# Moving the bf16 parts of the row maxima and some scaling of x from VectorE to GpSimd, with a new hand-written order

## The chip, the cores and the metric

One Trainium2 chip, all 8 cores, each on 8 of the 64 batches with no exchange between cores. The metric is the time of one execution on the slowest core, in microseconds (us).

## The reference, cut to what matters

Cross-attention over channels, then a feed-forward block with block-scaled quantisation. B, CH, T are 64, 64, 256; 8 heads of 8 channels; FF is 1024.

```
# attention: q from layernorm(x), k and v from ctx, all by 64x64 weights over the channels
q, k = rope(q, 4), rope(k, 4)
scores = einsum('bhqd,bhkd->bhqk', q, k) / sqrt(8)         # 256 x 256 for each of 64 heads of a core
x = x + proj(Wo, bo, softmax(scores) @ v)
# feed-forward: each last-axis block of 32 gets a power-of-two scale
h = layernorm(x)
amax = max(abs(block)); scale = 2 ** (floor(log2(amax)) - 2)
q_act(h) = round_and_clip(h / scale) * scale               # small float grid, clip at 7.5
inter = silu(q_act(h) @ q_w(w_gate).T) * (q_act(h) @ q_w(w_up).T)
x = x + q_act(inter) @ q_w(w_down).T
```

## The kernel before

A core's 8 batches go as 4 pairs (p = 0 to 3; a pair's 2 x 64 channels fill 128 partitions). A pair has two batches, so there are 8 batches n = 2p + b, and each has 8 steps of `scores`, `max`, `scores_t` and `exp` (64 each, numbered through).

For a batch, `scores` (L548) multiplies stacked bf16 parts of q and k into PSUM, and `head_max` on VectorE (L866) takes minus the maximum of each query row into `nm`. When 8 are there, `cut_max` splits the fp32 maxima into three bf16 parts in four dependent steps (high; rest = maximum - high; middle; low = rest - middle; L876 and L884, 128x16 each). `turn_max` (TensorE, L609) transposes them, `evacuate_max` (ScalarE, L738) copies them out, and `load_max` (SP's DMA queue, L486) writes them as three more rows under the q stack. `scores_t` (L562) then computes the transposed scores with the maximum already subtracted, `exp` (ScalarE, L720) follows, and `pv` (L574) multiplies with v. So the maxima of a batch have to be finished before its first `scores_t`.

After both batches of a pair come `turn_out`, `invert`, `divide`, `turn_back`, `project_out` and `residual` (attention's output), a layer norm (`ln2_*`, `normalise_x2` on GpSimd), and the quantisation of x: `x_amax`, `x_power` (its exponent bits), `x_inverse`, `x_scaled` (xn2 times inverse, L958), `x_round` (clip into fp8, L963), `x_quantise` (times power, L969), all on VectorE. `turn_xq` transposes, `gate_up` multiplies, and the same quantisation runs on the inner activations (`inner_scale`, `inner_quantise`; on GpSimd except for the last two of 8).

The weights come in 6 chunks (`load_weights`, 512 KB each) and pass through VectorE (`w_amax` L1047, `w_power`, `w_inverse`, `w_add` L402, `w_round` L1065 and L1068), ScalarE (`w_anchor`) and GpSimd (`w_scaled` L1198, `w_subtract` L1207, `w_quant` L1212). `rope`, `rest` and `low` on GpSimd make the parts of q and k of pairs 1 to 3; they go to a scratch in DRAM (`parts_out`) and come back as stacks (`stacks`); pair 0's first tiles are loaded directly.

The order of each engine's work is written out by hand: the table `AT` gives every piece of every stage a step number, and each engine goes through the steps in order and within a step through its stages. An engine never passes a piece whose semaphore is not there yet. The numbers are an order and no times.

Of the kernel before, what the change touches and what calls it, by code (L numbers as in the profile page):

```python
# [18 lines left out]
ALU = mybir.AluOpType  # L19
ACT = mybir.ActivationFunctionType  # L20
AX = mybir.AxisListType
# [56 lines left out]
    "store": (269, 298, 309, 312),  # L78
    "scores_t": (
# [3 lines left out]
    ),  # L83
    "scores": (
# [3 lines left out]
    ),  # L88
    "pv": (
        83, 85, 87, 92, 100, 103, 111, 112, 132, 133, 140, 147, 152, 159, 162, 166, 177, 183, 192, 195, 206, 207, 217,  # L90
        219, 224, 226, 234, 239, 250, 252, 253, 255,
    ),
    "project_qk": (5, 7, 13, 17, 23, 24, 57, 64),
    "project_v": (8, 9, 137, 169),
    "turn_max": (49, 74, 94, 122, 146, 163, 194, 218),
    "turn_out": (120, 173, 229, 259),
    "turn_back": (141, 184, 238, 269),
    "project_out": (158, 204, 241, 271),
    "turn_xq": (199, 232, 270, 287),
# [20 lines left out]
    "evacuate_weights": (119, 130, 179, 191, 252, 259),  # L120
    "max": (
# [3 lines left out]
    ),  # L125
# [62 lines left out]
def xattn_ffn(nc, x, ctx, w_attn, tables, w_gate, w_up, w_down, out, scratch):  # L188
# [4 lines left out]
    with ExitStack() as stack:  # L193
# [209 lines left out]


# [123 lines left out]
        def _(pe):  # L528
# [106 lines left out]
            def turn_xq(p):  # L635
                pe.wait_ge(s_xq, p + 1)
# [212 lines left out]
        def _(dve):  # L849
# [20 lines left out]
            def nm_as_bf16(b, name):  # L870

                return nm[:, b, NM.index(name), :].bitcast(BF16)[:, 1::2]

            def nm_round(b, name, to):

                return nc.vector.tensor_reduce(nm_as_bf16(b, to),  # L876
# [436 lines left out]
```

## Time and profile before

| | us |
|---|---|
| median of 3 runs | 140.71 (140.53 to 141.39) |
| the profiled execution | 141.56 |
| its span on core 7, the slowest (all: 138.4 to 139.5) | 139.5 |
| busy: TensorE | 106.1 (76%) |
| busy: VectorE | 115.6 (83%) |
| busy: ScalarE | 81.2 (58%) |
| busy: GpSimd | 79.7 (57%) |

All rows are of core 7 in one profiled execution. The span runs from the first to the last instruction, and the execution's time contains about 2 us around it. A busy share is a mean over stages with different limits, so each stretch has to be read by itself.

### The profile page before, as it was taken

The numbers are of one execution on the slowest core, as the hardware profiler recorded it, in microseconds if no ns is written. First come the engines' busy times: TensorE is split into PE (matmuls) and PEld (weight loads), VectorE is DVE, ScalarE is ACT, GpSimd is POOL, SyncE is SP. The second block draws the span as 40 slices with busy tenths as digits, with TensorE's granted clock in tenths as the row PEclk, the third lists the DMA queues.
The fourth block names the chain that finished last, engine by engine and source line by source line (L and its number), as shares of the span: only waits on it lengthen the run. The fifth ranks groups of instructions, "written<-read, shape, count | busy, mean of one in ns | idle before, by whom it ended". The sixth has DMA issues, their size and how long they took to land.

```text
span 139.5 us, 2267 instructions; the slowest of 8 cores (138.4 to 139.5 us)
## 1 busy us (share of the span) xinstructions
PE 106.1 (76%) x704; PEld 52.7 (38%) x704; DVE 115.6 (83%) x265; ACT 81.2 (58%) x154; POOL 79.7 (57%) x73
## 2 busy tenths in 40 slices
PE   0096758254796799999899999999999849487542
PEld 0074535011263332346454356333545524143330
DVE  5607999699899887799999999999969775998921
ACT  4024633910489474969887898889799722423130
POOL 7501189969997809856749654344378175345000
PEclk9999757755558658999999999999999995956855
DMA  5788955469365503019330300000000010001011
GB/s 99 159 276 184 281 192 89 83 143 296 84 197 99 137 16 99 4 37 217 93 113 6 113 8 0 0 4 7 4 2 5 0 38 0 0 0 38 0 40 38
DMA packets 13075, 11.15 MB, mean 80 GB/s; under 512 B 1531, under 2 KB 11387, under 8 KB 13063
## 3 DMA queue, kind: packets, MB, share of 16 engines
q1 hardware_dynamic: 12023, 10.61, 29.3%
q10 hardware_dynamic: 1040, 0.40, 1.7%
q8 instruction: 5, 0.08, 0.3%
q14 instruction: 7, 0.06, 0.1%
HBM read 7.21 MB, written 2.88 MB: 72 GB/s over the span
## 4 chain that ended last, share of the span: by engine, by line
PE 41%; DVE 32%; ACT 11%; issue 7%; SPq 3%; DMA 2%; POOL 1%; ACTq 0%; DVEq 0%
DVE nm L866 12%; PE ps L574 8%; PE ps L548 7%; PE ps L562 7%; PE ps L650 5%; PE ps L668 4%; ACT probs L720 4%; PE ps L590 3%; DVE q_stack L1071 3%; DVE w_am L1047 2%; ACT iq_t L756 2%; DMA x_in<-in_x 2%; SPq L437 2%; DVE w_inv L1057 2%; PE ps L633 1%
## 5 line engine op out<-in xcount | busy, mean ns | idle before, releaser
L866 DVE TENSOR_REDUCE nm<-ps 128x2 f32<-128x512 f32 x64 | 41.8, 681 | 3.6 <-PE ps L548 3.3
L720 ACT ACTIVATE probs<-ps 128x512 f32<-128x512 f32 x64 | 35.6, 604 | 7.6 <-PE ps L562 7.3
L548 PE MATMUL ps<-k_stack,q_stack 96*128 96x256 bf16 x128 | 26.9, 312 | 7.8 <-DVE nm L866 7.2
L562 PE MATMUL ps<-q_stack,k_stack 99*128 99x512 bf16 x64 | 23.4, 404 | 1.0 <-ACT probs L720 0.8
L574 PE MATMUL ps<-probs,v_sb 128*32 128x256 f32 x256 | 20.3, 404 | 0.0
L1207 POOL TENSOR_TENSOR w_r<-w_raw,w_anchor 128x1024 bf16<-128x1024 f32 x6 | 12.8, 2131 | 12.6 <-DVE w_raw L402 12.6
L548 PEld LDWEIGHTS ps<-k_stack,q_stack 96*128 96x128 bf16 x128 | 10.1, 102 | 23.8 <-DVE nm L866 11.9
L590 PE MATMUL ps<-xn,w_attn_sb 128*128 128x256 f32 x16 | 8.4, 626 | 10.7 <-POOL xn L1151 10.7
L1212 POOL TENSOR_TENSOR w_q<-w_r,w_pow 128x1024 bf16<-128x1024 bf16 x6 | 11.6, 1929 | 4.8 <-DVE w_r L1068 4.8
L408 POOL TENSOR_TENSOR y<-inter,inv 128x512 f32<-128x512 f32 x6 | 6.7, 1116 | 11.2 <-DVE inv L998 11.2
L1198 POOL TENSOR_TENSOR w_raw<-w_raw,w_inv 128x1024 f32<-128x1024 f32 x6 | 11.5, 1910 | 0.9 <-DVE w_inv L1057 0.8
L562 PEld LDWEIGHTS ps<-q_stack,k_stack 99*128 99x128 bf16 x64 | 6.2, 101 | 9.7 <-ACT probs L720 5.3
L783 ACT CAST parts_sb<-qk 128x768 bf16<-128x768 f32 (+1 forms) x8 | 5.8, 775 | 6.4 <-POOL qk L1181 4.6
L1146 POOL TENSOR_TENSOR rstd<-var,minus_half 128x1 f32<-128x1 f32 x4 | 2.7, 673 | 11.8 <-DVE var L861 11.8
L590 PEld LDWEIGHTS ps<-xn,w_attn_sb 128*128 128x128 f32 x16 | 4.4, 305 | 12.5 <-issue 7.5
L574 PEld LDWEIGHTS ps<-probs,v_sb 128*32 128x32 f32 x256 | 5.6, 110 | 7.7 <-issue 6.5
L756 ACT COPY iq_t<-ps 128x512 bf16<-128x512 bf16 x8 | 4.7, 591 | 6.5 <-PE ps L659 6.5
L797 ACT ACTIVATE tanh_sb<-ps 128x512 f32<-128x512 f32 x8 | 4.9, 611 | 6.2 <-PE ps L650 6.2
L590 PE MATMUL ps<-c_in,w_attn_sb 128*128 128x256 f32 x16 | 7.8, 587 | 0.0
L402 DVE TENSOR_TENSOR w_raw<-w_raw,w_anchor 128x1024 f32<-128x1024 f32 x6 | 7.3, 1216 | 0.0
L766 ACT ACTIVATE qk_raw<-ps,tables_sb 128x256 f32<-128x256 f32 x8 | 3.3, 469 | 6.8 <-PE ps L590 6.8
L1047 DVE TENSOR_REDUCE w_am<-w_raw 128x32 f32<-128x1024 f32 x6 | 7.2, 1208 | 0.0
(96 smaller groups left out, 209.0 us busy)
## 6 DMA issues: line engine op xcount, KB each, us to landing
parts_scratch<-parts_sb SPq DMA_DIRECT2D x12, 192.0 KB, 3.8
q_stack<-parts_scratch SPq DMA_DIRECT2D x12, 96.0 KB
k_stack<-parts_scratch SPq DMA_DIRECT2D x6, 192.0 KB
w_raw<-in_w_gate SPq DMA_DIRECT2D x2, 512.0 KB, 7.3
w_raw<-in_w_up SPq DMA_DIRECT2D x2, 512.0 KB, 8.9
w_raw<-in_w_down SPq DMA_DIRECT2D x2, 512.0 KB, 7.3
x_in<-in_x SPq DMA_DIRECT2D x4, 128.0 KB, 3.6
c_in<-in_ctx SPq DMA_DIRECT2D x4, 128.0 KB, 5.1
```

What stands on the lines that cost most here:

```text
L402: ops.tensor_tensor(y, y, w_anchor[:, c % 2, :], ALU.add).then_inc(done, 1)
L548: mm = nc.tensor.matmul(ps[:, S_BANK + hh, qt * T:(qt + 1) * T], q_stack[0:STACK_ROWS, slot, hh, tile, qt * P:(qt + 1) * P], k_stack[0:STA ...
L562: nc.tensor.matmul(ps[:, T_BANK + kt, :], k_stack[0:SHIFT_ROWS, slot, tile, kt * P:(kt + 1) * P], q_stack[0:SHIFT_ROWS, slot, :, tile, :], ...
L574: mm = nc.tensor.matmul(ps[32 * j:32 * j + 32, O_BANK, g * T:(g + 1) * T], v_sb[:, p % 2, kt, 8 * b + 4 * g + j, :], probs[:, quad % 2, j ...
L590: nc.tensor.matmul(ps[:, M0 + i // 2, (i % 2) * T:(i % 2 + 1) * T], w_qk[:, i, :], src, start=True, stop=True).then_inc(s_qkp, 1)
L720: nc.scalar.activation(probs[:, (n // 4) % 2, (n // 2) % 2, n % 2, :], ps[:, T_BANK + n % 2, :], ACT.Exp, scale=HD ** -0.5).then_inc(s_exp, 1)
L756: nc.scalar.copy(iq_t[:, n, :], m2_bf[:, 0:HALF]).then_inc(s_iqe, 1)
L866: nc.vector.tensor_reduce(nm[:, b, NM.index("maximum"), at:at + NQ], ps[:, S_BANK + n % 2, :].rearrange("p (q k) -> p q k", q=NQ), AX.X, A ...
L1047: nc.vector.tensor_reduce(chunk(w_am, c, SCALES), blocks(chunk(w_raw, c)), AX.X, ALU.max, apply_absolute_value=True).then_inc(s_wam, 1)
L1198: nc.gpsimd.tensor_tensor(blocks(chunk(w_raw, c)), blocks(chunk(w_raw, c)), spread(chunk(w_inv, c, SCALES), SCALES), ALU.mult).then_inc(s_ ...
L1207: nc.gpsimd.tensor_tensor(w_r[:, c % 2, :], chunk(w_raw, c), w_anchor[:, c % 2, :], ALU.subtract).then_inc(s_wr, 1)
L1212: nc.gpsimd.tensor_tensor(blocks(chunk(w_q, c)), blocks(w_r[:, c % 2, :]), spread(chunk(w_pow, c, SCALES), SCALES), ALU.mult).then_inc(s_w ...
```

## The change

1. `cut_max` moves from VectorE to GpSimd. The two roundings become `tensor_copy`, the two subtractions `tensor_tensor` (on VectorE all four were `tensor_reduce`). `head_max` now waits, at the first maximum of a batch, until the rest of an earlier batch has been taken.
2. `x_scaled` and `x_quantise` of pairs 0 to 2 (`POOL_X`) move to GpSimd. Pair 3's stay on VectorE, on semaphores of their own. `x_power` and `x_round` also wait for the previous `x_quantise`.
3. The table `AT` is new throughout, with 298 steps instead of 313. All of x and ctx is loaded ahead of weight chunk 2; chunks 3 and 4 are loaded behind the first tiles of batch 0; the first `scores_t` stand ahead of pair 3's projection; the last `w_add` and two `w_round` stand behind the last maximum.

The table cut to the stages that the text speaks of:

```diff
...
-    "load_weights": (3, 4, 6, 7, 35),
-    "load_inputs": (2, 5, 27, 46),
-    "parts_out": (40, 67, 112),
-    "stacks": (22, 28, 52, 57, 85, 107, 133, 157),
-    "load_max": (51, 77, 97, 126, 152, 166, 197, 221),
+    "load_weights": (3, 8, 29, 30, 48),
+    "load_inputs": (4, 5, 6, 7),
+    "parts_out": (40, 65, 107),
+    "stacks": (23, 31, 50, 54, 82, 96, 126, 148),
+    "load_max": (47, 64, 92, 118, 136, 159, 191, 206),
...
-    "project_qk": (5, 7, 13, 17, 23, 24, 57, 64),
-    "turn_max": (49, 74, 94, 122, 146, 163, 194, 218),
-    "turn_back": (141, 184, 238, 269),
-    "turn_xq": (199, 232, 270, 287),
+    "project_qk": (6, 8, 14, 19, 25, 28, 55, 60),
+    "turn_max": (46, 62, 90, 112, 134, 157, 189, 203),
+    "turn_back": (130, 178, 224, 254),
+    "turn_xq": (193, 220, 255, 272),
...
     "cut_max": (
-        43, 44, 46, 48, 59, 60, 61, 65, 89, 90, 91, 92, 106, 111, 112, 113, 131, 137, 138, 141, 156, 157, 158, 160,
-        180, 181, 187, 189, 208, 212, 215, 216,
+        41, 43, 44, 45, 55, 57, 58, 60, 79, 85, 87, 88, 107, 108, 109, 110, 122, 126, 127, 128, 141, 142, 143, 146,
+        168, 183, 184, 186, 193, 194, 195, 198,
     ),
-    "ln1_stats": (0, 9, 18, 31),
-    "x_scaled": (195, 226, 260, 283),
-    "x_round": (196, 228, 261, 284),
-    "x_quantise": (198, 230, 263, 286),
+    "ln1_stats": (0, 10, 17, 23),
+    "x_scaled": (179, 215, 250, 267),
+    "x_round": (183, 216, 252, 269),
+    "x_quantise": (185, 217, 254, 270),
...
-    "w_add": (45, 85, 116, 142, 173, 202),
-    "w_round": (40, 64, 69, 108, 109, 133, 140, 161, 169, 186, 197, 241),
-    "w_scaled": (27, 47, 58, 99, 127, 135),
-    "w_amax": (12, 22, 23, 27, 62, 66),
+    "w_add": (42, 60, 122, 143, 179, 195),
+    "w_round": (40, 56, 58, 87, 114, 141, 142, 160, 169, 193, 194, 223),
+    "w_scaled": (30, 35, 80, 111, 116, 136),
+    "w_amax": (13, 24, 29, 41, 54, 77),
...
-STEPS = 313
+STEPS = 298
+POOL_X = (0, 1, 2)
```

In the old order the 64 `scores_t` begin at steps 62, 63, 67, `max[7]`, `max[15]` and `max[63]` stand at 42, 58 and 206, and `exp[56]` and `exp[63]` at 235 and 251. In the new one these are 53, 54, 57; 39, 53 and 191; 219 and 237. The new and moved code:

```diff
+        def x_scale(eng, ops, done, p):
+            eng.wait_ge(s_inv1, p + 1)
+            wait(eng, s_r1, p)
+            ops.tensor_tensor(blocks(y1[:, :]), blocks(xn2[:, :]), spread(inv1[:, :], 8), ALU.mult).then_inc(done, 1)
+
+        def x_quantise(eng, ops, done, p):
+            eng.wait_ge(s_r1, p + 1)
+            wait(eng, s_xqt, p)
+            ops.tensor_tensor(blocks(xq[:, :]), blocks(r1[:, :]), spread(pow1[:, :], 8), ALU.mult).then_inc(done, 1)
...
             def head_max(n):
                 b, at = (n // 8) % 2, NQ * (TILES * (n % 2) + (n % 8) // 2)
                 dve.wait_ge(s_s, n + 1)
+                if n % 8 == 0:
+                    wait(dve, s_nmr, n // 8 - 1)
...
+            def nm_round(b, name, to):
+
+                return nc.gpsimd.tensor_copy(nm_as_bf16(b, to), nm[:, b, NM.index(name), :])
+
+            def nm_subtract(b, first, second, to):
+
+                return nc.gpsimd.tensor_tensor(to, nm[:, b, NM.index(first), :], nm[:, b, NM.index(second), :],
+                                               ALU.subtract)
+
+            def cut_max(p, b, stage):
+
+                n = 2 * p + b
+                if stage == 0:
+                    pool.wait_ge(s_max, 8 * n + 8)
+                    wait(pool, s_nmt, n - 1)
...
```

On GpSimd `cut_max` stands within a step behind `rope` and ahead of `rest`; `x_scaled` and `x_quantise` stand behind `normalise_x2` and ahead of `inner_scale`.

## Rows read from the trace of the kernel before

**Rows 1.** Busy time of each engine in stretches; x is the count of instructions.

```profile
core 7: us, PE busy (x) PEld busy (x) DVE busy (x) ACT busy (x) POOL busy (x), PEclk, DMA share, GB/s
23.20:93.00 69.80, 59.20 (x421) 26.66 (x423) 64.73 (x138) 50.88 (x95) 48.75 (x33) 0.83 0.35 89
26.00:46.00 20.00, 12.68 (x43) 5.54 (x44) 19.28 (x40) 10.31 (x19) 17.87 (x15) 0.58 0.63 154
46.00:70.00 24.00, 22.82 (x180) 9.97 (x181) 21.39 (x44) 17.86 (x32) 15.54 (x10) 0.86 0.32 82
70.00:107.50 37.50, 37.24 (x324) 17.54 (x327) 35.05 (x93) 32.82 (x67) 21.69 (x17) 1.00 0.08 24
```

**Rows 2.** Waits: us in total, times, longest.

```profile
POOL w_r L1207 <- DVE w_raw L402: 12.6, 5, 4.3
PEld ps L548 <- DVE nm L866: 11.9, 25, 1.9
...
PE ps L548 <- DVE nm L866: 7.2, 9, 1.9
```

**Rows 3.** VectorE by line and shape: busy, mean ns, idle before.

```profile
L866 DVE TENSOR_REDUCE nm<-ps 128x2 f32<-128x512 f32 x64 | 41.8, 681 | 3.6 <-PE ps L548 3.3
...
L969 DVE TENSOR_TENSOR xq<-r,pow 128x256 bf16<-128x256 fp8e4 x4 | 1.7, 423 | 0.0
```

**Rows 4.** VectorE in order of time: start, us, instruction.

```profile
25.71 0.43 DVE L852 BATCH_NORM_STATS2 bn<-x_in 128x6 f32<-128x256 f32 x1 [1.20 <-DMA x_in<-in_x]
...
27.11 1.13 DVE L1057 TENSOR_SCALAR w_inv<-w_pow 128x32 int32<-128x32 int32 x1
...
32.22 1.21 DVE L402 TENSOR_TENSOR w_raw<-w_raw,w_anchor 128x1024 f32<-128x1024 f32 x1
...
36.62 1.29 DVE L866 TENSOR_REDUCE nm<-ps 128x2 f32<-128x512 f32 x2 [0.17 <-PE ps L548]
...
70.27 0.17 DVE L876 TENSOR_REDUCE nm<-nm 128x16 bf16<-128x16 f32 x1
70.36 0.68 DVE L866 TENSOR_REDUCE nm<-ps 128x2 f32<-128x512 f32 x1
...
92.41 0.68 DVE L866 TENSOR_REDUCE nm<-ps 128x2 f32<-128x512 f32 x1
...
110.69 0.42 DVE L969 TENSOR_TENSOR xq<-r,pow 128x256 bf16<-128x256 fp8e4 x1
```

**Rows 5.** GpSimd: by line and shape, then in order of time.

```profile
L408 POOL TENSOR_TENSOR y<-inter,inv 128x512 f32<-128x512 f32 x6 | 6.7, 1116 | 11.2 <-DVE inv L998 11.2
...
L1222 POOL CAST ident<-ident_f 128x128 bf16<-128x128 f32 x1 | 0.3, 289 | 0.1
...
L1216 POOL MEMSET minus_half<- 128x1 f32 x1 | 0.1, 98 | 0.0
...
27.11 1.09 POOL L1174 TENSOR_TENSOR qk_sin<-qk_rot,tables_sb 128x512 f32<-128x512 f32 x1
...
32.30 1.56 POOL L1151 TENSOR_SCALAR xn<-x_in,minus_mean,rstd 128x256 f32<-128x256 f32 x1
```

**Rows 6.** SP's queue, then how long weight loads took to land.

```profile
22.75 0.68 SPq L448 DMA_DIRECT2D x_in<-in_x  x1
...
29.40 3.64 SPq L464 DMA_DIRECT2D parts_scratch<-parts_sb  x4
...
34.90 0.83 SPq L486 DMA_DIRECT2D q_stack<-nm_t  x1
...
DMA to landing us min/median/max: 5.3/8.0/9.3
```

**Rows 7.** TensorE: the first shifted scores in order of time.

```profile
40.07 1.06 PE L562 MATMUL ps<-q_stack,k_stack 99*128 99x512 bf16 x2
```

**Rows 8.** ScalarE in order of time.

```profile
101.11 1.09 ACT L720 ACTIVATE probs<-ps 128x512 f32<-128x512 f32 x2
...
114.55 0.37 ACT L751 COPY xq_t<-ps 128x256 bf16<-128x256 bf16 x1 [0.45 <-PE ps L639]
```

More of the change, by code:

```diff
@@ new lines @@
+    "ln2_moments": (167, 203, 236, 259),
+    "ln2_scales": (168, 204, 237, 260),
+    "x_amax": (174, 208, 244, 263),
+    "x_scaled": (179, 215, 250, 267),
+    "x_round": (183, 216, 252, 269),
+    "x_quantise": (185, 217, 254, 270),
+    "silu": (199, 207, 228, 241, 261, 272, 278, 285),
+    "inner": (205, 210, 232, 243, 262, 273, 279, 287),
+    "inter_amax": (211, 215, 235, 245, 266, 274, 280, 289),
+    "inner_scale": (222, 235, 244, 252, 272, 277, 286, 294),
+    "inter_round": (225, 238, 247, 255, 275, 283, 288, 295),
@@ new lines @@
+    "inner_quantise": (227, 239, 255, 256, 279, 284, 291, 296),
+    "finish": (254, 281, 293, 297),
+    "w_add": (42, 60, 122, 143, 179, 195),
+    "w_round": (40, 56, 58, 87, 114, 141, 142, 160, 169, 193, 194, 223),
+    "w_anchor": (36, 54, 112, 139, 150, 155),
+    "normalise_x": (3, 14, 24, 42),
+    "rest": (33, 56, 89),
+    "low": (38, 61, 103),
+    "normalise_x2": (171, 207, 243, 262),
+    "w_scaled": (30, 35, 80, 111, 116, 136),
+    "w_subtract": (51, 63, 129, 147, 187, 199),
+    "w_quant": (93, 98, 154, 162, 208, 229),
@@ L635, in turn_xq @@
             def turn_xq(p):
-                pe.wait_ge(s_xq, p + 1)
+                wait_x(pe, s_xq, s_xq_v, p)
                 take(M2, frees=(s_xqe, p + 1))
@@ L868, in head_max @@
                                         AX.X, ALU.max, negate=True).then_inc(s_max, 1)
[L870 to L876, printed above, removed]
-                                               nm[:, b, NM.index(name), :].rearrange("p (h one) -> p h one", one=1),
-                                               AX.X, ALU.max)
-            def nm_subtract(b, first, second, to):
-                at, end = NM.index(first), NM.index(second)
-                pair = nm[:, b, at:end + 1:end - at, :].rearrange("p two h -> p h two")
-                return nc.vector.tensor_reduce(to, pair, AX.X, ALU.subtract)
-            def cut_max(p, b, stage):
-                n = 2 * p + b
-                if stage == 0:
-                    dve.wait_ge(s_max, 8 * n + 8)
-                    wait(dve, s_nmt, n - 1)
-                    if n == 0:
-                        dve.wait_ge(s_zero, 3)
-                    nm_round(b, "maximum", "high").then_inc(s_nmh, 1)
-                elif stage == 1:
-                    dve.wait_ge(s_nmh, n + 1)
-                    nm_subtract(b, "maximum", "high", nm[:, b, NM.index("rest"), :]).then_inc(s_nmr, 1)
-                elif stage == 2:
-                    dve.wait_ge(s_nmr, n + 1)
-                    nm_round(b, "rest", "middle").then_inc(s_nmm, 1)
-                else:
-                    dve.wait_ge(s_nmm, n + 1)
-                    nm_subtract(b, "rest", "middle", nm_as_bf16(b, "low")).then_inc(s_nml, 1)
             def heads_turned():
@@ L1074, in _ @@
                     head_max(n)
-                for i in due(step, "cut_max"):
-                    cut_max(i // 8, (i // 4) % 2, i % 4)
                 for i in due(step, "first_rotation"):
@@ L1103, in _ @@
                 for p in due(step, "x_scaled"):
-                    x_scaled(p)
+                    if p not in POOL_X:
+                        x_scale(dve, nc.vector, s_y1_v, p)
                 for p in due(step, "x_round"):
@@ L1107, in _ @@
                 for p in due(step, "x_quantise"):
-                    x_quantise(p)
+                    if p not in POOL_X:
+                        x_quantise(dve, nc.vector, s_xq_v, p)
                 for i in due(step, "silu"):
@@ L1194, in cut_low, with nm_as_bf16 @@
                                         ALU.subtract).then_inc(s_low[p], 1)
+            def nm_as_bf16(b, name):
+                return nm[:, b, NM.index(name), :].bitcast(BF16)[:, 1::2]
+            def nm_round(b, name, to):
[8 more added lines that the diff above has]
+                    wait(pool, s_nmt, n - 1)
+                    if n == 0:
+                        pool.wait_ge(s_zero, 3)
+                    nm_round(b, "maximum", "high").then_inc(s_nmh, 1)
+                elif stage == 1:
+                    pool.wait_ge(s_nmh, n + 1)
+                    nm_subtract(b, "maximum", "high", nm[:, b, NM.index("rest"), :]).then_inc(s_nmr, 1)
+                elif stage == 2:
+                    pool.wait_ge(s_nmr, n + 1)
+                    nm_round(b, "rest", "middle").then_inc(s_nmm, 1)
+                else:
+                    pool.wait_ge(s_nmm, n + 1)
+                    nm_subtract(b, "rest", "middle", nm_as_bf16(b, "low")).then_inc(s_nml, 1)
             def weight_scaled(c):
@@ L1234, in _ @@
                     rope(1 + i // 3, i % 3)
+                for i in due(step, "cut_max"):
+                    cut_max(i // 8, (i // 4) % 2, i % 4)
                 for i in due(step, "rest"):
@@ L1240, in _ @@
                     normalise_x2(p)
+                for p in due(step, "x_scaled"):
+                    if p in POOL_X:
+                        x_scale(pool, nc.gpsimd, s_y1, p)
+                for p in due(step, "x_quantise"):
+                    if p in POOL_X:
+                        x_quantise(pool, nc.gpsimd, s_xq, p)
                 for i in due(step, "inner_scale"):
```

113 lines of the change are left out of this document (48 added, 65 removed), and 24 rows, old and new, of the table AT.

## The prediction

> **What bounds the kernel now.** I read the views in this order. First the cores: they end within 1.1 us of each other, so core 7's profile stands for all. Its span is 139.5 us and its execution took 141.56 us, so 2.1 us lie around the span; that execution is 0.85 us above the median of the runs shown (140.71). I work out the change of the span and take it off the median.
>
> Then the windows [rows 1]. From 23.2 us (the first head maximum) to 93.0 us (the last) VectorE is busy 64.7 of 69.8 us. From 70.0 to 107.5 us TensorE (37.2 of 37.5) and VectorE (35.1) are full and ScalarE is close (32.8). From 107.5 us on nobody is full, and only the last pair's chain of dependent steps counts. GpSimd is the slack engine: 48.8 of 69.8 us.
>
> So there are three stretches. A: 23 to about 46 us, paced by VectorE; TensorE waits for head maxima, 19.1 us in all, most of it this early [rows 2]. B: 46 to 107.5 us, VectorE full, TensorE filling up. C: the tail, 32.0 us between the last exponential and the end.
>
> **The change on VectorE, up to the last head maximum.** What leaves that stretch:
> - Cutting. Of 32 steps 28 stand ahead of the last maximum. One takes 0.17 us, but instructions overlap by 0.08: the cut begins at 70.27 and the maximum behind it at 70.36 [rows 4]. So a cut costs 0.09 us between others and 0.17 us where the next step waits for it. I take 0.13: 28 x 0.13 = 3.6 us (2.5 to 4.8).
> - Scaling and re-multiplying x of pair 0: 0.42 us for the one [rows 3] and the same for the other, 0.8 us. Pairs 1 and 2 follow the last maximum, where VectorE has gaps.
> - The order now puts one weight add (L402: 1.21 us [rows 4] less the overlap, 1.1) and two weight clamps (L1068, net 0.35 each) behind the last maximum: 1.8 us.
> - x of pair 3 is loaded only at 22.75 us, behind the first tiles [rows 6]; VectorE stands 1.20 us for it [rows 4], and its statistics (0.9 us with the small steps) lie between maxima. All inputs are now loaded up front and the statistics run ahead of the first maximum: 2.1 us.
> - Against it, the fourth weight amax (L1047, as long as the add) moves behind the first maximum: 1.1 us added.
> Sum: 3.6 + 0.8 + 1.8 + 2.1 - 1.1 = 7.2 us less VectorE work ahead of the last maximum (8.4 with cuts at 0.17). That is the most stretches A and B give.
>
> **What is late next, stretch A.** The first shifted scores (L562, scores_t) start at 40.07 us [rows 7], behind a query and key projection of pair 3. In the new order scores_t[0] and [1] stand right behind scores[15] and ahead of that projection. scores[15] waits for maximum 13, which ends at 37.9 us [rows 4]. From it I take 2.1 (x of pair 3) and 0.5 (four cuts) and add 1.1 (the amax): 36.4 us. The scores follow at once, so scores_t[0] starts near 36.6 us, 3.5 us earlier. Its shift rows must be there: the first batch's cut ends on VectorE at 34.2 us; on GpSimd it stands behind low part 1, with about the same work ahead of that as before, and ends near 31 us. SP issues load_max[0] then right behind parts_out[0], at 33.1 us instead of 34.90 [rows 6]; with 0.8 us of issue and an estimated 2 us to land it is there at 35.9. So the maxima set the start: -3.5 us. It may be -4.9, if the 1.4 us that small VectorE steps lose here to GpSimd (below) go too, and -1.5 if the new load order costs 2 us: chunks 3 and 4 now go out behind the first tiles and ahead of the second batch's. The amax of chunk 3 is due at about 29 us; weights take 5.3 to 9.3 us to land, which from 22.75 us gives 28.1 to 32.0 [rows 6]. I take 0.5 us as likely and set it against the small gain.
>
> **Stretch B.** From 46 to 70 us TensorE shows 22.8 of 24 us busy [rows 1], but the ends of matmuls are modelled and its granted clock is 0.86 there, so it is not yet at its peak. VectorE's work there shrinks by 9 cuts (1.2 us) and the collisions named below (0.5 us): -1.7 us. From 70 us on TensorE has the full clock and no gap, and ScalarE is 88% busy; there less VectorE work buys nothing. That is why I don't take the whole 7.2: the other 2.0 us turn into VectorE waiting for scores. Sum for the last exponential: -3.5 - 1.7 = -5.2 us.
>
> **Stretch C.** Pair 3 stays on VectorE with its order. For pair 2 scaling and re-multiplying go to GpSimd, where 128x512 takes 1116 ns [rows 5], so 128x256 some 0.56 us against 0.42, plus a hop of about 0.2 us each: +0.7 us on its chain. The cover is the turn of xq of pair 2, which stands behind turn_back[3]: xq is ready at 111.1 us and its turned copy starts only at 114.55 us [rows 4, 8]. If that cover is gone, the tail grows: x_scaled[2] and x_quantise[2] stand around inner_scale[3] (1.1 us), so by 0 to 1 us. I take 0.
>
> **GpSimd's side.** No row shows its cut. Nearest: a memset of 128x1 (98 ns) below, a cast of 128x128 (289 ns) above [rows 5]; 512 elements at 1116 ns leave little for 16, so I take 0.15 us. With a hop of 0.2 us three times, four steps make 1.2 us against 0.7 on VectorE. All 32 and the six x steps (3.4 us) put 8 to 13 us on an engine that is idle for 60. The cuts have cover too: maximum 63 ends at 93.0 us, but exponential 56, the first that needs its batch, starts at 101.11 [rows 4, 8], 8 us behind, while cut, turn, copy and load need about 4 (34.2 to 37.7 us for the first batch).
>
> The two engines collide: an inverse took 1.13 us at 27.11 where it takes 0.17, while GpSimd's qk_sin ran from 27.11, and GpSimd's xn took 1.56 us from 32.30 where it takes 0.55, until VectorE's 1.21 us add from 32.22 had ended [rows 4, 5]. By these rows the price is small: six adds of 1.2 us cover 7.3 of 139.5 us, so one or two of the 38 new GpSimd instructions meet one, for 1 us each, on the slack engine; and each of them can hold up a small VectorE step by no more than its own 0.15 to 0.56 us, some 1 us in all. I leave it in the range. The Trainium skill ("SBUF — State Buffer", Who interferes with whom) speaks against the change here: a tensor_reduce never contends, whereas a GpSimd instruction and a VectorE one with two SBUF inputs exclude each other for a whole instruction. The two rows agree with the second half.
>
> **Rivals.**
> 1. The cuts were hidden anyway, and TensorE with ScalarE is the bound from the first exponential on. Then only the load order counts, -1.5 to -3 us: 138.4 us. For it: 37.2 of 37.5 us after 70. Against: no exponential can start ahead of its batch's maxima, and those are VectorE's.
> 2. The weights' new place eats the start: chunk 3 lands at 31 to 32 us, the tiles of batch 1 queue behind 1 MB, and chunk 5 stands ahead of batch 2's stack. 2 + 1 + 1 us of the 5.2 are given back: -1.2 us, 139.5 us, within 1%. For it: the DMA engines' share of 0.63 from 26 to 46 us [rows 1].
> 3. Slower: GpSimd's queue becomes the pace of the exponentials. Its cuts stand in order among 1.9 us weight steps (batch 2: between cuts 8 and 9) and, for batch 6, behind x_scaled[0] and x_quantise[0], which wait for VectorE's inverse and clamp. It decides from 4 us of delay on, the lag of 8 less the chain of 4; beyond it each late batch stops TensorE and ScalarE, which can't catch up after 70 us. Four batches 2 us over the cover cost 8 us: -5.2 + 8 = +2.8, 143.5 us. For it: GpSimd 17.9 of 20 us busy from 26 to 46 us [rows 1]. Against: 12.6 us of its idle time is spent waiting for VectorE's adds [rows 2].
>
> **How the numbers follow.** Forecast 140.7 - 5.2 = 135.5 us, chance 0.62, its own range 132.3 (all 8.4 us come through) to 137.5. Rival 1 has 0.13, rival 2 0.12, rival 3 0.13. A measurement of this kernel tells about 1% from no change. Faster by over 1%: forecast and rival 1, 0.75; within 1%: rival 2, 0.12; slower: rival 3, 0.13. High end of the range: the start at -1.5 and nothing in B, 139.2.
>
> **What would show it.** Right: the first L562 near 36.6 us, the last L866 near 86 to 88, the last exponential near 102, the tail still 32 us, VectorE's idle before L866 up from 3.6 us [rows 3] to about 6, cut rows on GpSimd near 0.15 us. Wrong: TensorE's turn of the maxima (L609) waiting for GpSimd (rival 3); VectorE idle before an amax on a DMA (rival 2); the last L866 far earlier but not the last L720 (rival 1). TensorE's clock could break all of it: it is 0.58 from 26 to 46 us, with 12.7 of 20 us busy [rows 1], and a change there moves every score.

## The result and the profile after

The changed kernel takes 136.35 us (median of 4 runs, 135.82 to 137.09), the kernel before 140.9 beside it: ratio 0.968 [0.961, 0.974], faster by 4.5 us. The forecast was 135.5 us. The profiled execution took 137.09 us, 1.8 us more than its longest span.

The first view, the spans of the cores, says something that the time alone doesn't. In the profiled execution they end 3.0 us apart, where they were within 1.1 (in the other three 1.4 to 2.6 apart, with another core last each time):

```profile
core 0: 133.7 us, clock 0.863
core 1: 135.3 us, clock 0.877
...
core 7: 132.3 us, clock 0.868
```

Core 1 sets the time and has all rows below unless another core is named. To compare kernels without the luck of one core, I took four marks on all 8 cores of each profiled execution (start of the first `scores_t`, end of the last head maximum, end of the last exponential, and from there to the end) and their medians, in us. The right columns are of experiments that are told below.

| kernel | first scores_t (range) | last max | last exp | tail | ratio of times to before |
|---|---|---|---|---|---|
| before | 39.5 (39.4-40.1) | 92.8 | 107.2 | 31.5 | 1 |
| changed | 37.0 (36.1-38.7) | 85.4 | 101.7 | 31.4 | 0.968 |
| new order alone | 39.4 (37.9-40.9) | 94.2 | 111.7 | 32.2 | 1.053 |
| new order, x moved, cuts not | 38.4 (38.0-41.1) | 91.6 | 107.8 | 31.3 | 1.025 |
| new order, cuts moved, x not | 37.0 (36.1-37.8) | 86.9 | 103.9 | 32.9 | 0.999 |
| the same, subtract behind xq | 37.3 (36.1-38.6) | 85.9 | 102.2 | 32.5 | 0.978 |
| old order, cuts moved | 41.6 (41.4-41.7) | 92.0 | 106.5 | 31.8 | 1.001 |
| old order, cuts and x moved | 41.7 (41.5-42.4) | 92.4 | 107.0 | 32.8 | 1.006 |
| old order, inputs up front | 39.1 (39.0-39.5) | 92.3 | 106.7 | 31.3 | 0.998 |
| changed, each cut twice | 37.8 (36.6-38.5) | 89.2 | 106.6 | 31.4 | 0.998 |
| changed, weights behind tiles | 38.2 (37.0-39.0) | 87.6 | 103.9 | 31.6 | 0.978 |
| changed, weights up front | 36.5 (36.1-36.8) | 85.2 | 101.5 | 31.3 | 0.958 |
| the same, quant behind x | 36.4 (36.1-36.8) | 85.0 | 102.5 | 31.4 | 0.968 |
| weights up front, amax later | 36.3 (35.9-36.4) | 86.2 | 102.5 | 31.4 | 0.971 |

On the median core the last maximum ends 7.4 us earlier, the last exponential 5.5, and the tail is the same.

By stretch, as [rows 1]:

```profile
core 1: us, PE busy (x) PEld busy (x) DVE busy (x) ACT busy (x) POOL busy (x), PEclk, DMA share, GB/s
23.60:87.70 64.10, 53.97 (x412) 26.38 (x410) 57.31 (x103) 49.01 (x91) 56.58 (x61) 0.87 0.43 108
26.00:46.00 20.00, 12.93 (x46) 6.04 (x45) 16.27 (x26) 9.35 (x19) 17.82 (x20) 0.57 0.61 166
46.00:70.00 24.00, 22.46 (x201) 10.99 (x204) 22.18 (x41) 21.57 (x41) 22.69 (x25) 1.00 0.50 117
```

VectorE has 7.4 us less work up to the last maximum (64.7 to 57.3), while GpSimd goes from 48.8 of 69.8 us to 56.6 of 64.1: from 46 to 70 us it is busy for 22.7 of 24.

TensorE changed too: from 46 to 70 us its mean granted clock is 1.00 where it was 0.86 [rows 1]. In the kernel before, the clock falls to its lower level (1.2 GHz) once more for 6.9 us, on all 8 cores, from 46.0 to 48.0 us on; on core 7 TensorE had just waited 1.23 us for a maximum. In the changed kernel the clock rises at 39.3 to 44.0 us and stays at its upper level (2.4 GHz) on all cores until behind the last exponential. Core 7 before, then after, in the columns above:

```profile
46.30:53.20 6.90, 6.54 (x34) 2.23 (x33) 5.99 (x11) 4.34 (x7) 2.64 (x3) 0.51 0.26 67
46.30:53.20 6.90, 5.77 (x54) 2.53 (x57) 6.71 (x12) 6.54 (x13) 6.76 (x8) 1.00 0.36 97
```

All of the gain at the last exponential is made by the end of that stretch. On the median core the first exponential ends 2.1 us earlier; from its end to that of the ninth it takes 8.7 us instead of 12.4, and from there to the last 54.1 instead of 53.8.

GpSimd's groups show its load from the other side (busy, mean ns, idle before), VectorE's below them:

```profile
L1217 POOL TENSOR_TENSOR w_r<-w_raw,w_anchor 128x1024 bf16<-128x1024 f32 x6 | 12.8, 2125 | 0.0
L1180 POOL CAST nm<-nm 128x16 bf16<-128x16 f32 x16 | 6.9, 434 | 2.8 <-DVE nm L888 2.1
L1184 POOL TENSOR_TENSOR nm<-nm 128x16 bf16<-128x16 f32 x8 | 3.8, 473 | 0.6
L1184 POOL TENSOR_TENSOR nm<-nm 128x16 f32<-128x16 f32 x8 | 2.0, 255 | 0.3
...
L888 DVE TENSOR_REDUCE nm<-ps 128x2 f32<-128x512 f32 x64 | 40.9, 683 | 7.0 <-PE ps L568 6.7
L1035 DVE TENSOR_SCALAR w_inv<-w_pow 128x32 int32<-128x32 int32 x6 | 1.8, 338 | 0.0
```

The weight subtract waited 12.6 us for VectorE's adds [rows 2]; now it never waits. The cuts cost 12.7 us on GpSimd. An undisturbed step takes 0.20 to 0.22 us and the mean is 0.40, above all because five of the 32 take 1.14 to 1.22. In order of time, GpSimd and then VectorE:

```profile
32.70 0.20 POOL L1180 CAST nm<-nm 128x16 bf16<-128x16 f32 x1
32.98 1.22 POOL L1184 TENSOR_TENSOR nm<-nm 128x16 bf16<-128x16 f32 x1
```

```profile
31.78 1.21 DVE L1025 TENSOR_REDUCE w_am<-w_raw 128x32 f32<-128x1024 f32 x1
32.91 1.22 DVE L405 TENSOR_TENSOR w_raw<-w_raw,w_anchor 128x1024 f32<-128x1024 f32 x1
```

The cut at 32.98 us ends with the add that began at 32.91; the cut at 32.70 runs beside a reduction of the same length and isn't touched. The Trainium skill ("SBUF — State Buffer", Who interferes with whom) says both: a tensor_reduce never contends, and of two instructions that do, the later one is blocked for all of the other. The rows agree, 0.20 beside 1.22 us. (Of the prediction's two rows only the second shows two SBUF inputs; the inverse has one tensor as input and was blocked as well.)

The start of stretch A on core 1 and on core 7 (TensorE; in brackets the idle time before, and what ended it):

```profile
29.59 1.03 PE L568 MATMUL ps<-k_stack,q_stack 96*128 96x256 bf16 x4 [3.04 <-DMA k_stack<-parts_sb]
31.83 1.03 PE L568 MATMUL ps<-k_stack,q_stack 96*128 96x256 bf16 x4 [1.20 <-DMA k_stack<-parts_sb]
...
38.70 0.63 PE L582 MATMUL ps<-q_stack,k_stack 99*128 99x512 bf16 x1
```

```profile
29.13 1.03 PE L568 MATMUL ps<-k_stack,q_stack 96*128 96x256 bf16 x4 [1.54 <-DMA k_stack<-parts_sb]
...
36.15 1.06 PE L582 MATMUL ps<-q_stack,k_stack 99*128 99x512 bf16 x2
```

This is where the cores of the profiled execution part: core 1 waits 4.2 us for the second batch's tiles, core 7 1.5, and the first `scores_t` [rows 7] follows at 38.70 or 36.15 us. SP's queue on core 1 shows what is in flight (start, us of issuing):

```profile
22.58 0.57 SPq L477 DMA_DIRECT2D w_raw<-in_w_up  x1
23.20 0.51 SPq L477 DMA_DIRECT2D w_raw<-in_w_down  x1
23.87 1.69 SPq L457 DMA_DIRECT2D q_stack<-parts_sb  x2
```

### The profile page after: what moved, and what is told of

The parts are those of the page before. It is cut to its first block, busy times and chain, and to the rows that moved or that the text cites. A ratio compares the mean times of both kernels' runs of the same rounds, so it can differ in the third digit from the quotient of the medians.

```text
span 135.3 us, 2282 instructions; the slowest of 8 cores (132.3 to 135.3 us)
## 1 busy us (share of the span) xinstructions
PE 104.1 (77%) x704; PEld 54.2 (40%) x704; DVE 109.8 (81%) x227; ACT 81.3 (60%) x154; POOL 94.5 (70%) x111
## 4 chain that ended last, share of the span: by engine, by line
PE 43%; DVE 24%; POOL 9%; issue 8%; ACT 7%; DMA 5%; ACTq 3%; DVEq 0%; POOLq 0%
DVE nm L888 10%; PE ps L610 8%; PE ps L594 8%; PE ps L568 7%; PE ps L582 6%; PE ps L670 5%; DMA k_stack<-parts_sb 5%; PE ps L688 3%; DVE q_stack L1049 3%; ACTq L457 2%; ACT probs L740 2%; ACT iq_t L776 2%; DVE w_am L1025 2%; PE ps L639 2%; POOL y L411 2%
## 5 line engine op out<-in xcount | busy, mean ns | idle before, releaser
L888 DVE TENSOR_REDUCE nm<-ps 128x2 f32<-128x512 f32 x64 | 40.9, 683 | 7.0 <-PE ps L568 6.7
L740 ACT ACTIVATE probs<-ps 128x512 f32<-128x512 f32 x64 | 36.1, 598 | 4.4 <-PE ps L582 2.9
L568 PE MATMUL ps<-k_stack,q_stack 96*128 96x256 bf16 x128 | 25.7, 299 | 7.6 <-DMA k_stack<-parts_sb 4.2
L582 PE MATMUL ps<-q_stack,k_stack 99*128 99x512 bf16 x64 | 22.8, 399 | 0.8 <-ACT probs L740 0.7
L594 PE MATMUL ps<-probs,v_sb 128*32 128x256 f32 x256 | 18.0, 386 | 0.0
L594 PEld LDWEIGHTS ps<-probs,v_sb 128*32 128x32 f32 x256 | 6.3, 108 | 6.9 <-issue 3.7
L1180 POOL CAST nm<-nm 128x16 bf16<-128x16 f32 x16 | 6.9, 434 | 2.8 <-DVE nm L888 2.1
L610 PE MATMUL ps<-c_in,w_attn_sb 128*128 128x256 f32 x16 | 8.5, 633 | 0.0
L434 POOL TENSOR_TENSOR iq<-r,pow 128x512 bf16<-128x512 fp8e4 x6 | 6.4, 1074 | 2.2 <-DVE r L983 2.2
L688 PE MATMUL ps<-down_t,iq_t 128*128 128x256 bf16 x32 | 6.3, 361 | 1.7 <-ACT iq_t L776 1.5
```

The costliest lines, as they stand in the source:

```text
L568: mm = nc.tensor.matmul(ps[:, S_BANK + hh, qt * T:(qt + 1) * T], q_stack[0:STACK_ROWS, slot, hh, tile, qt * P:(qt + 1) * P], k_stack[0:STA ...
L582: nc.tensor.matmul(ps[:, T_BANK + kt, :], k_stack[0:SHIFT_ROWS, slot, tile, kt * P:(kt + 1) * P], q_stack[0:SHIFT_ROWS, slot, :, tile, :], ...
L594: mm = nc.tensor.matmul(ps[32 * j:32 * j + 32, O_BANK, g * T:(g + 1) * T], v_sb[:, p % 2, kt, 8 * b + 4 * g + j, :], probs[:, quad % 2, j ...
L610: nc.tensor.matmul(ps[:, M0 + i // 2, (i % 2) * T:(i % 2 + 1) * T], w_qk[:, i, :], src, start=True, stop=True).then_inc(s_qkp, 1)
L688: mm = nc.tensor.matmul(m2_half, iq_t[:, i // 4, (i % 4) * P:(i % 4 + 1) * P], down_t[:, i, :], start=(i == 0), stop=(i == 7))
L740: nc.scalar.activation(probs[:, (n // 4) % 2, (n // 2) % 2, n % 2, :], ps[:, T_BANK + n % 2, :], ACT.Exp, scale=HD ** -0.5).then_inc(s_exp, 1)
```

## Experiments

All ratios are to the kernel before, timed beside each.

**Order and engines apart.** Which of the three parts pays? First the order without the moves (the code of before with the whole new table of its 298 steps):

```diff
-STEPS = 313
+STEPS = 298
```

> The kernel before with the new table of steps alone; cuts and the scaling and re-multiplying of x stay on VectorE. If the engines matter (my prediction's sum: 3.6 us of cuts and 0.8 us of x ahead of the last maximum, of which 2 us were slack), it lies 2.4 to 4.4 us above the changed kernel: 139 us, last head maximum near 91 us. If the new order does it all (the cuts were hidden): within 0.7 us of the changed kernel's 136.35 us.

148.58 us, 1.053 [1.048, 1.058]: 7 us slower, not 2.8 us faster as the prediction's terms for the order give. VectorE and GpSimd in order of time:

```profile
64.50 1.98 DVE L1057 TENSOR_SCALAR w_inv<-w_pow 128x32 int32<-128x32 int32 x2
...
91.83 1.67 DVE L969 TENSOR_TENSOR xq<-r,pow 128x256 bf16<-128x256 fp8e4 x1
```

```profile
64.52 3.79 POOL L1198 TENSOR_TENSOR w_raw<-w_raw,w_inv 128x1024 f32<-128x1024 f32 x2 [3.94 <-DVE w_inv L1057]
...
91.03 2.19 POOL L1207 TENSOR_TENSOR w_r<-w_raw,w_anchor 128x1024 bf16<-128x1024 f32 x1 [3.65 <-DVE w_raw L402]
```

An inverse releases GpSimd's `w_scaled`, which starts at once, and VectorE's next two inverses, 0.17 us each as a rule, take 1.98; `xq` of pair 0 takes 1.67 instead of 0.42 us beside a subtract. TensorE then waits 1.87 us for the next maximum, and its clock falls to 1.2 GHz for 3.4 us (95.4 to 98.8). It falls on all 8 cores, on two of them for 6.8 us. VectorE's groups:

```profile
L402 DVE TENSOR_TENSOR w_raw<-w_raw,w_anchor 128x1024 f32<-128x1024 f32 x6 | 8.0, 1340 | 0.0
...
L1057 DVE TENSOR_SCALAR w_inv<-w_pow 128x32 int32<-128x32 int32 x6 | 4.5, 778 | 0.0
L1068 DVE TENSOR_SCALAR w_r<-w_r 128x1024 bf16<-128x1024 bf16 x6 | 4.0, 674 | 0.0
...
L969 DVE TENSOR_TENSOR xq<-r,pow 128x256 bf16<-128x256 fp8e4 x4 | 3.5, 864 | 0.1
```

Against the changed kernel (7.3, 1.8, 3.3 and, at 0.42 each, 1.7 us) that is 5.9 us of blocking on VectorE.

The same can be summed over all of VectorE's instructions up to the last maximum. An instruction counts as blocked by the time that it is longer than the fastest twentieth of its kind in all the traces here, where that is over 0.1 us. On the median core these sums are, in us,

| | blocked, VectorE | last max |
|---|---|---|
| before | 3.8 | 92.8 |
| changed | 3.5 | 85.4 |
| new order alone | 8.8 | 94.2 |
| new order, x moved, cuts not | 7.5 | 91.6 |
| new order, cuts moved, x not | 4.9 | 86.9 |
| changed, each cut twice | 5.7 | 89.2 |

and on GpSimd 2.0 us before and 6.0 in the changed kernel. New order alone has 5.0 us more blocking than before and by the prediction's terms 2.8 us less work: 2.2 us later, where 1.4 were measured.

Then the moves without the order. Cuts alone, in the old table (`POOL_X = ()`):

> The old order with only the cuts moved to GpSimd. If VectorE's load counts by itself: 2 to 3.5 us below the kernel before, 138 us. If GpSimd's queue, in an order not made for it, holds the cuts back (a cut step took 0.20 us undisturbed and 0.43 on average in the changed kernel, on a queue full of 1.9 us weight steps): no gain or slower, 140.5 to 143 us, with TensorE's turn of the maxima waiting for GpSimd.

141.35 us, 1.001 [0.998, 1.004]. GpSimd, and VectorE's maxima:

```profile
31.43 1.19 POOL L1177 CAST nm<-nm 128x16 bf16<-128x16 f32 x1
...
33.56 1.91 POOL L1205 TENSOR_TENSOR w_raw<-w_raw,w_inv 128x1024 f32<-128x1024 f32 x1
35.43 0.22 POOL L1181 TENSOR_TENSOR nm<-nm 128x16 bf16<-128x16 f32 x1
```

```profile
L885 DVE TENSOR_REDUCE nm<-ps 128x2 f32<-128x512 f32 x64 | 41.4, 682 | 8.7 <-PE ps L565 8.5
```

In the kernel before, VectorE's last cut of that batch stands at (core 7)

```profile
34.03 0.18 DVE L884 TENSOR_REDUCE nm<-nm 128x16 bf16<-128x32 f32 x1
```

In the old order the first batch's last cut on GpSimd stands behind a weight step and ends 1.4 us later than that, and the first `scores_t` starts 2.1 us later. VectorE has its 3.6 us, and waits longer for scores (8.7 us instead of 3.6 [rows 3]). The result is a balance. TensorE's clock doesn't fall a second time on any core, and from the first to the ninth exponential it takes 8.7 us instead of 12.4; after the late start and 1.1 us lost behind the ninth, 0.8 us of that is left at the last exponential, and the tail is 0.3 us longer.

Both moves, in the old table:

> Old order, both the cuts and x of pairs 0 to 2 on GpSimd. With the old order, moving the cuts alone gave 1.0009; in the new order moving x gave 3% and moving the cuts 5.7%. Theory A (order and place only pay together, since in the old order TensorE and ScalarE, not VectorE, end last behind the maxima): ratio 0.990 to 1.003. Theory B (x's steps are what costs on VectorE, whatever the order): ratio 0.97 to 0.98.

141.95 us, 1.006 [1.003, 1.009], just over the range of the first theory: in the old order the moves buy nothing in all.

The load order by itself (before, with `"load_inputs": (2, 5, 5, 5)`):

> The kernel before, with one change: x and ctx of pairs 2 and 3 are loaded at step 5, up front, instead of at steps 27 and 46. The prediction gave this part 1.2 us (VectorE's stall for x of pair 3) of the 2.1 it put in the sum. Theory A (the stall was on the path): the stall is gone, first scores_t 1.2 us earlier, ratio 0.990 to 0.993. Theory B (the weights or tiles then land later by as much, or VectorE only waits for scores instead): stall gone, ratio 0.997 to 1.005.

140.76 us, 0.998 [0.996, 1.000]. The stall of 1.2 us is gone; first `scores_t` and last exponential come 0.4 to 0.5 us earlier. A third of that term came through.

In the new table, x on GpSimd and the cuts on VectorE:

> The changed kernel with the cuts back on VectorE as tensor_reduce; scaling and re-multiplying of x stay on GpSimd. The new order alone gave 148.6 us, 12.2 us above the changed kernel. If the cuts are what the new order can't carry on VectorE: 144 to 148 us. If it is the x steps (their place between cuts of batch 6, and a two-input VectorE step that waits for GpSimd): under 139 us.

144.64 us, 1.025 [1.022, 1.028]; in the profiled execution the slowest core ends 2.3 us behind the median one (141.7 and 139.5), which the marks in the table don't show. The cuts' move is worth 5.7% here, and the last maximum 6.2 us, where the cuts' move alone was worth nothing in the old table. The inverse's mean is 779 ns, 2.6 us in all more than in the changed kernel, and by the sums above VectorE has 4.0 us more blocking up to the last maximum: more than the 3.6 us of work that the cuts are.

Cuts on GpSimd, x all on VectorE (`POOL_X = ()`):

> The changed kernel with the x steps of pairs 0 to 2 back on VectorE, cuts on GpSimd. By my sum these steps are 0.8 us ahead of the last maximum and nothing on the tail: 136.4 to 137.2 us. If GpSimd's queue behind the last maximum is a chain by itself (the changed kernel's chain runs through it for 9% of the span), relieving it is worth 1 us: 135.4 us.

141.15 us, 0.999 [0.996, 1.001]: moving x is worth 3%, where the prediction had 0.8 us. One instruction explains much of it. VectorE, GpSimd and TensorE on core 2 (on all 8 `xq` takes 1.76 or 1.77):

```profile
82.93 1.77 DVE L416 TENSOR_TENSOR xq<-r,pow 128x256 bf16<-128x256 fp8e4 x1
```

```profile
82.28 2.13 POOL L1214 TENSOR_TENSOR w_r<-w_raw,w_anchor 128x1024 bf16<-128x1024 f32 x1 [2.88 <-DVE w_raw L405]
```

```profile
85.35 0.39 PE L565 MATMUL ps<-k_stack,q_stack 96*128 96x256 bf16 x2 [1.83 <-DVE nm L885]
```

TensorE waits some 1.8 us for the next maximum on every core. On four of them (0, 1, 3 and 4) its clock then falls to 1.2 GHz for 3.4 us, and these have spans of 137.3 to 138.3 us; on the other four it doesn't, and they have 135.2 to 136.4. Core 0, where it falls, and core 2 in the same stretch:

```profile
85.90:89.30 3.40, 3.40 (x23) 1.05 (x21) 2.85 (x5) 1.89 (x5) 2.16 (x5) 0.50 0.04 8
85.90:89.30 3.40, 3.01 (x28) 1.50 (x29) 3.09 (x5) 2.58 (x6) 1.92 (x4) 1.00 0.02 4
```

**Is it the collision?** The same kernel, with that subtract held back until `xq` of pair 0 is made. No work is taken away:

```diff
             def weight_subtract(c):
...
                 wait(pool, s_wq, c - 1)
+                if c == 4:
+                    pool.wait_ge(s_xq, 1)
```

> New order, cuts on GpSimd, all of x on VectorE, and GpSimd's subtract of weight chunk 4 now waits until VectorE has made xq of pair 0. With x all on VectorE the ratio to the kernel before was 0.9985; there VectorE's xq of pair 0 took 1.76 us instead of 0.42 while that subtract ran (2.12 us from 83.09). Theory A (that collision is a large part of the 3% which x on VectorE costs): xq of pair 0 is back to 0.42 us, the last head maximum ends 1.3 us earlier and the ratio falls by 0.007 to 0.012, to about 0.988. Theory B (the 1.7 us of work in x's steps and their place between maxima cost, not the collision): ratio stays within 0.003 of 0.9985, or rises where the subtract's delay of 2 us reaches the cut of the last batch.

138.31 us, 0.978 [0.974, 0.983]: 2.8 us less, more than the first theory had. VectorE, GpSimd and TensorE on core 0:

```profile
84.64 0.41 DVE L416 TENSOR_TENSOR xq<-r,pow 128x256 bf16<-128x256 fp8e4 x1
```

```profile
85.23 2.12 POOL L1216 TENSOR_TENSOR w_r<-w_raw,w_anchor 128x1024 bf16<-128x1024 f32 x1 [4.10 <-DVE xq L416]
```

```profile
85.72 0.39 PE L565 MATMUL ps<-k_stack,q_stack 96*128 96x256 bf16 x2 [0.48 <-DVE nm L885]
```

`xq` takes 0.41 or 0.42 us on all cores, the median last maximum ends 1.0 us earlier and the last exponential 1.7. TensorE's clock falls on no core. GpSimd stands still for 4.1 us for it and the kernel gains. Of the 3% for x's move, 2 are this one collision and what follows from it: the wait itself on all cores, and the stretch at the lower clock on half of them. The other 1% (0.5 us at the last maximum, 1.1 in the tail) is the work itself together with a smaller block: `xq` of pair 2 still takes 0.93 us on VectorE.

**Is GpSimd slack?** Each cut step is run a second time into a spare tile:

> The changed kernel with each of the 32 cut steps done twice on GpSimd, the first time into a spare tile. It adds 32 x 0.15 to 0.2 us, 5 to 6 us, and up to 12 us with collisions, to an engine that was idle for 40 us. If GpSimd has slack as I predicted: under 0.7 us slower. If its queue sets the pace of the exponentials or of x of pair 1: 2 to 4 us slower.

140.95 us, 0.998 [0.995, 1.001]: 3% slower than the changed kernel for 7.0 us more of GpSimd work (19.7 us of cuts instead of 12.7). VectorE's clamps now wait for GpSimd and are blocked more:

```profile
L1048 DVE TENSOR_SCALAR w_r<-w_r 128x1024 bf16<-128x1024 bf16 x6 | 4.8, 799 | 0.5 <-POOL w_r L1222 0.5
```

The last maximum ends 3.8 us later, with 2.2 us more blocking on VectorE. So in the new order GpSimd is no slack engine.

**The weights' new place.** Chunks 3 and 4 issued behind the second batch's tiles instead of ahead of them:

```diff
-    "load_weights": (3, 8, 29, 30, 48),
+    "load_weights": (3, 8, 32, 33, 48),
-    "w_amax": (13, 24, 29, 41, 54, 77),
+    "w_amax": (13, 24, 29, 53, 54, 77),
```

> The changed kernel with weight chunks 3 and 4 loaded behind the second batch's tiles, and the amax of chunk 3 moved behind maximum 15. If the 4.2 us that the scores wait for a tile in the changed kernel come from the weights' traffic, those waits fall under 1 us, the first shifted scores of the slowest core go from 38.7 to about 36.5 us and the time falls by 1.5 to 2 us: 134.6 us. If the tiles are late for another reason (their own queue): waits stay and the time is 136.3 us or more.

138.25 us, 0.978 [0.975, 0.982], slower than the changed kernel. On its slowest core a wait for the tiles is still there, though they are issued 1.2 us sooner:

```profile
35.17 1.03 PE L568 MATMUL ps<-k_stack,q_stack 96*128 96x256 bf16 x4 [2.56 <-DMA k_stack<-parts_sb]
```

The place in the queue isn't it, then. The amax moved as well, so this kernel alone can't say what its other 1% is. Chunks 3 and 4 issued right behind chunk 2, long before the tiles (`"load_weights": (3, 8, 9, 10, 48)`):

> The changed kernel with weight chunks 3 and 4 loaded up front again, behind the inputs, as the kernel before did. If their place is what delays the tiles: the scores' waits for a tile fall to the 1 us of before, time 134.6 us. If the traffic of 1 MB only moves its harm to the first tiles: the first maximum comes later than 23.6 us and the time is 136 to 138 us.

135.06 us, 0.958 [0.954, 0.961], the best version of all. No wait for tiles is left on the slowest core; TensorE there:

```profile
29.13 1.12 PE L568 MATMUL ps<-k_stack,q_stack 96*128 96x256 bf16 x4 [1.08 <-DVE nm L888]
```

The median core gains 0.2 us and the slowest 1.9 (135.3 to 133.4): the first `scores_t` start within 0.7 us of each other instead of 2.6.

**Two attempts to go further.** From the version with the weights up front, GpSimd's `w_quant` of chunk 4 moved from behind `normalise_x2` of pair 1 to behind its `xq` (step 208 to 217), to give x the engine first:

> The kernel with the weights up front (135.06 us) and the fifth w_quant (1.9 us on GpSimd) moved behind x_quantise of pair 1. If GpSimd's queue is on the chain there, x of pair 1 is ready 1.5 to 1.9 us earlier and the time falls by 0.5 to 1.5 us: 134.2 us. If TensorE's and ScalarE's work is the bound there: no change, 135.1 us.

136.64 us, 0.968 [0.964, 0.971]: 1% lost. `xq` was not ready earlier (its inverse comes from VectorE), and the 1.9 us step now lies over two inverses. VectorE here, and then with `w_quant` at its old place:

```profile
95.00 1.96 DVE L976 TENSOR_SCALAR inv<-pow 128x16 int32<-128x16 int32 x2
```

```profile
94.74 0.29 DVE L976 TENSOR_SCALAR inv<-pow 128x16 int32<-128x16 int32 x2
```

`divide` stands behind them, and TensorE, which was full, waits 1.06 us for it; the last exponential comes 1.0 us later.

VectorE's amax of chunk 3 behind the first 16 maxima instead of among them (`"w_amax": (13, 24, 29, 54, 55, 77)`, weights up front):

> The new order with weight chunks 3 and 4 loaded up front (ratio 0.9575), and now VectorE's amax of weight chunk 3 (1.21 us) at step 54 instead of 41, behind the 16 first maxima instead of between them. Theory A (the maxima of the first two batches pace the start, as the prediction has it): first scores_t up to 1.1 us earlier, ratio 0.950 to 0.955. Theory B (the sum of VectorE's work ahead of the last maximum is what counts, and that is the same): ratio 0.956 to 0.960.

136.78 us, 0.971 [0.966, 0.976]: outside both theories. The first `scores_t` gains 0.2 us, and the shift makes the second add meet `low` (VectorE and GpSimd on core 7; 2.20 to 2.22 us on all 8 cores):

```profile
40.27 2.20 DVE L405 TENSOR_TENSOR w_raw<-w_raw,w_anchor 128x1024 f32<-128x1024 f32 x1
```

```profile
40.24 1.15 POOL L1171 TENSOR_TENSOR parts_sb<-qk_rest,parts_sb 128x512 bf16<-128x512 f32 x1 [0.28 <-ACT parts_sb L810]
```

With the amax at its place the add comes first, and a cut on GpSimd pays:

```profile
40.04 1.22 DVE L405 TENSOR_TENSOR w_raw<-w_raw,w_anchor 128x1024 f32<-128x1024 f32 x1
```

```profile
40.15 1.20 POOL L1184 TENSOR_TENSOR nm<-nm 128x16 bf16<-128x16 f32 x1
```

A start 30 ns behind or 110 ns ahead decides here which engine loses the microsecond. The add is late on all cores, yet four of them (0, 2, 3 and 5) lose little: their last maximum ends at 85.4 to 85.8 us (85.0 to 85.8 with the amax at its place) and their spans are 133.1 to 133.7 (132.6 to 133.4). On the other four TensorE's clock falls to 1.2 GHz for 3.4 us, their last maximum ends at 86.7 to 87.0 and their spans are 134.6 to 135.0. Cores 0 and 7, in the columns of the windows above:

```profile
45.50:49.00 3.50, 3.19 (x28) 1.09 (x21) 3.32 (x6) 2.79 (x6) 3.23 (x5) 1.00 0.55 123
45.50:49.00 3.50, 3.50 (x22) 0.94 (x14) 2.66 (x5) 1.37 (x3) 3.14 (x5) 0.51 0.64 142
```

This is one kernel in one execution, so it gives the price of such a stretch: from the end of the first exponential to that of the ninth it takes 9.5 us on the four cores without it and 10.9 to 11.1 on the four with it, 1.5 us. The wait ahead of it doesn't tell which core is struck: TensorE waited 0.8 to 1.8 us for a maximum on the four spared (1.77 on core 0), 0.8 to 1.3 on the four struck (1.31 on core 7).

## Why the prediction was right in its sum and wrong in its parts

1. **The three stretches and their marks: right or close.** Last L888 ends at 87.7 us on core 1 and 85.4 on the median core (forecast 86 to 88), the last exponential at 104.0 and 101.7 (about 102), on the median core 5.5 us earlier (5.2).
2. **VectorE's sum, 7.2 us: right in total** (7.4 at the last maximum of the median core, 7.4 less busy), **wrong in its parts.** Order and loads, taken as 2.8 us saved, cost 1.4 us at the last maximum when made alone; the cuts, taken at 3.6, move it by 6.2 in the new table and 0.8 in the old; x, taken at 0.8, by 1.5. The step that failed is the adding itself: each term was priced as if the other edits left the meetings of the two engines as they were. In the changed kernel VectorE is blocked no more than before, 3.5 against 3.8 us, so "some 1 us in all" holds for the two edits together; but the new order alone has 8.8, and the moves take that away again. That the sum came out at 7.2 is luck in this part: 2.8, 3.6 and 0.8 stand for -1.4, 6.2 and 1.5, measured by taking each part away or adding it by itself, and these don't add up either.
3. **Stretch A, first scores_t at 36.6 us: right for the median core (37.0) and wrong for the one that sets the time (38.70).** The term was 0.5 us for a late chunk 3, whose amax didn't wait. What was late were the tiles, for which core 1 waited 4.2 us, and of which rival 2 spoke. That covers the 0.9 us between forecast and result: with the weights up front the time is 135.06 us. `load_max` was issued at 34.90 us there, not 33.1: the first batch's cut ended at 34.2, not near 31, its maxima late by the tiles and its last step blocked by the add; on the other seven cores it ended at 31.9 to 33.2. (The 19.1 us of waits for maxima in the prediction add two views of one engine; by [rows 1] TensorE was idle for 10.6 us in all.)
4. **Stretch B, -1.7 us: too small**, -3.0 between the two marks on the median core. The 2.0 us "into VectorE waiting for scores" did not go there: its idle time before maxima is 4.4 us on the median core, 4.2 before. They lie behind the last maximum, from which the last exponential is now 16.3 instead of 14.4 us away; there 19 exponentials still have to come instead of 16, and TensorE is busy 16.1 of 16.3 us. And less VectorE work isn't all that stretch B gained: the fall of TensorE's clock to 1.2 GHz for 6.9 us, for which the sum had no term, is gone. A fall for 3.4 us cost 1.5 us in the last experiment, so by an estimate from that price it can be as much as the 3.0 us that the stretch gained. No run takes the fall away and changes nothing else, so the shares stay open, and the measured -3.0 us doesn't confirm the mechanism that the forecast gave for B. On core 1, 7.0 us idle looks like the forecast 6, but core 7, with 2.7 us less wait for tiles, has 3.3.
5. **Tail at 0: right** (31.4 to 31.5), and so was its cover. `xq` of pair 2 is ready at 110.26 us and its turn stands until 110.72 for a copy of `turn_back`'s. Left on VectorE it would even cost 1.1 us: it takes 0.93 us there, blocked.
6. **A cut step at 0.15 us on GpSimd: mis-sized**, 0.20 to 0.22 alone and 0.40 in the mean, 12.7 us instead of 4.8, because five instead of one or two are blocked for 1 us. **GpSimd as the slack engine: wrong.** Its idle time, 21.1 of 69.8 us up to the last maximum, is 7.5 of 64.1: 7.8 us more work and a stretch 5.7 us shorter.
7. **Rivals.** Rival 1 (the cuts hidden anyway) holds in the old table, 1.001, and not in the new. Rival 2 happened in part: the weights' place costs 1% of the time (0.968 against 0.958), where it had 4 us. Rival 3 didn't: on core 1 the cuts end at 90.1 us, and the first exponential that needs the last ones starts at 97.0. But its engine was the right one to fear: 7 us more on it undo the change.

The new order alone loses 3 us more between last maximum and last exponential than before. Of these the changed kernel has 1.9 too, the 19 exponentials instead of 16; in the rest lies the fall of the clock, from which cores with 3.4 us of it need 17.1 to 17.8 us there and the two with 6.8 us need 18.6, where the changed kernel needs 16.3.

Not shown: what the absence of the low clock from 46 to 53 us is worth by itself; and how much of the 5.7% for the cuts is their work (3.6 us by the forecast) and how much blocking (4.0 us), since both change together and 6.2 us came of them at the last maximum.

## What to carry to other kernels

Price a move between VectorE and GpSimd together with the order, and count for each small VectorE step which long two-input GpSimd step it will meet: the loser waits until the other ends, and one such wait of 1.35 us ahead of the last maximum cost 2% of the time, half of the cores paying a second time by TensorE's clock. A wait put into the engine that has idle time, so that it starts behind the small step, can pay. When a small shift costs more than its size, look at the granted clock of every core, not only of the slowest: the price may be TensorE's. Read all cores before the time: 1 MB of weights beside small urgent tiles made one core late, and that one is the time.

## What the runs showed of the hardware

- Blocking holds for tiny operations too: an int32 tensor_scalar of 128x16 goes from 0.15 to about 1 us, a cast of 128x16 from 0.20 to 1.19, a two-input 128x256 multiply on VectorE from 0.42 to 1.77, a 128x1024 add from 1.22 to 2.20.
- A 128x16 cast or subtract takes 0.20 to 0.22 us on GpSimd, 0.17 to 0.18 as a reduction on VectorE (means, [rows 4] show one), which no trace here shows blocked (0.15 to 0.19 us in all 1,024 of four kernels).
- In two kernels (x on VectorE; amax later) TensorE's clock fell from 2.4 to 1.2 GHz for 3.4 us on four of the 8 cores and not on the others, with the same program and TensorE waits of 1.8 us on all in the one, of 0.8 to 1.8 us in the other. It cost 1.5 us in the one with the later amax, and 0.9 to 1.6 us between last maximum and last exponential in the other.
- Tiles of 24 and 48 KB beside 1 MB of weights land up to 3 us late on some cores and in time on others, whichever was issued first; with the weights gone all 8 cores agree within 0.7 us.
